# Last stage of a graph kernel: block numbers loaded into registers between other instructions, and gather indices staged by another engine

## What was changed

The eight block numbers of a group are no longer loaded in two portions of four behind the two `lo_hot` instructions, but in portions of two, two and four behind selections 1, 3 and 5 of the weights. VectorE's copy of two index columns into `idx_now` is gone; SyncE moves them with a DMA of its own, after the gathers that read the old ones have landed, ahead of every second load of rows. GpSimd waits for that DMA's semaphore.

```diff
+LOADED_AFTER = {1: 2, 3: 2, 5: 4}
@@ -362,7 +363,7 @@
         rden_flipped = sem("rden_flipped")
         rden_taken = sem("rden_taken")
         rden_out = sem("rden_out")
-        idx_ready = sem("idx_ready")
+        idx_in = sems("idx_in", 2)
         rden_in = sems("rden_in", 2 * FETCHES)
         rden_ready = sem("rden_ready")
         lo_in = sems("lo_in", 2)
@@ -571,10 +572,22 @@
 
             for q in range(QUADS):
                 load_quad(q, 0)
+            def stage_fetch(h, group):
+
+                sp.dma_start(idx_now[:, h * FETCHES:(h + 1) * FETCHES],
+                             src_t[:, ds(group * HALF + LOOKS, FETCHES)]).then_inc(idx_in[h], 16)
+
+            for h in range(2):
+                stage_fetch(h, h)
             sp.wait_ge(rden_taken, 1)
             sp.dma_start(table_r.rearrange("(h p) o -> h (p o)", p=P), rden_rows).then_inc(rden_out, 16)
             with sp.Fori(0, TURNS - 1) as i:
                 for q in range(QUADS):
+                    if q % 2 == 0:
+                        for k in range(FETCHES):
+                            sp.wait_ge(rden_in[q // 2 * FETCHES + k], 16 * (i + 1))
+                        stand_alone(sp)
+                        stage_fetch(q // 2, 2 * i + q // 2 + 2)
                     sp.wait_ge(rows_used, USED + LAYER_B * T + i * TPI + (q + 1) * QUAD)
                     stand_alone(sp)
                     load_quad(q, i + 1)
@@ -688,9 +701,9 @@
                     pool.tensor_scalar(hot[:, j, :], iota_f[:, :], rel_now[:, t:t + 1], weight[:, t:t + 1],
                                        ALU.is_equal, ALU.mult).then_inc(hot_pool, 1)
 
-            def fetch_half(group, h):
-
-                pool.wait_ge(idx_ready, group + 1)
+            def fetch_half(lap, h):
+
+                pool.wait_ge(idx_in[h], 16 * (lap + 1))
                 stand_alone(pool)
                 for k, j in enumerate(FETCHED):
                     pool.indirect_dma_start(out=rden_e[:, h * HALF + j:h * HALF + j + 1], out_offset=None, in_=table_r,
@@ -699,11 +712,11 @@
 
             pool.wait_ge(rden_out, 16)
             for h in range(2):
-                fetch_half(h, h)
+                fetch_half(0, h)
             with pool.Fori(0, TURNS - 1) as i:
                 for h in range(2):
                     weigh_half(i, h)
-                    fetch_half(2 * i + h + 2, h)
+                    fetch_half(i + 1, h)
             for h in range(2):
                 weigh_half(TURNS - 1, h)
 
@@ -1465,9 +1478,6 @@
             own.add(dve.tensor_single_scalar(hi_t.bitcast(i32), src_t[:, :], 7, ALU.logical_shift_right))
             own.wait()
             dve.tensor_copy(hi_t, hi_t.bitcast(i32)).then_inc(hi_ready, 1)
-            for h in range(2):
-                dve.tensor_copy(idx_now[:, h * FETCHES:(h + 1) * FETCHES],
-                                src_t[:, h * HALF + LOOKS:(h + 1) * HALF]).then_inc(idx_ready, 1)
             dve.wait_ge(den_added, 8 + T + TPI + 1)
             own.add(dve.tensor_scalar(rden, den_ps, float(np.finfo(np.float32).tiny), None, ALU.max))
             own.wait()
@@ -1489,29 +1499,28 @@
             dve.wait_ge(hi_ready, 1)
             dve.wait_ge(exp_kept, TURNS + 1)
 
-            def hot_lo(s, group, lap, added_next=None):
+            def hot_lo(s, group, lap):
 
                 dve.wait_ge(lo_in[s], 16 * (lap + 1))
-                windows = []
                 for q in range(LO_HOTS):
                     e0, e1 = q * QUAD * P, min((q + 1) * QUAD, LOOKS) * P
                     dve.tensor_scalar(lo_hot[:, s, e0:e1], lo_row[:, s, e0:e1], node_c[:, 0:1], None,
                                       ALU.is_equal).then_inc(lo_hot_ready, 1)
-                    if added_next is not None:
-                        windows += load_windows(added_next * HALF + q * QUAD, DVE_E, QUAD)
-                return windows
-
-            def weights_of(s, group, lap, more):
+
+            def weights_of(s, group, lap, added_next=None):
 
                 here = slice(s * HALF, (s + 1) * HALF)
                 dve.wait_ge(hot_act, len(HOT_ACT) * (group + 1))
                 dve.wait_ge(hot_pool, len(HOT_POOL) * (group + 1))
                 dve.tensor_copy(rel_2[:, :, here], rel_both[:, :, ds(group * HALF, HALF)])
                 dve.wait_ge(looked_up, group + 1)
+                windows = []
                 for j in LOOKED:
                     of = ps[4 + 2 * s + j // QUAD][:, (j % QUAD) * HI:(j % QUAD + 1) * HI]
                     ins = dve.scalar_tensor_tensor(chosen[:, j, :], iota_f[:, 0:HI], hi_t[:, ds(group * HALF + j, 1)], of,
                                                    ALU.is_equal, ALU.mult, accum_out=rden_e[:, s * HALF + j:s * HALF + j + 1])
+                    if added_next is not None and LOADED_AFTER.get(j):
+                        windows += load_windows(added_next * HALF + len(windows), DVE_E, LOADED_AFTER[j])
                 own.add(ins)
                 given = exp_both[:, :, ds(TPI + group * HALF, HALF)]
                 dve.lower_ap(given)
@@ -1520,9 +1529,7 @@
                 own.wait()
                 dve.tensor_tensor(weight_2[:, :, here], rden_e[:, here].rearrange("p (o t) -> p o t", o=1).to_broadcast([P, 2, HALF]),
                                   given, ALU.mult).then_inc(weight_ready, 1)
-                if more:
-                    first = (group + 2) * HALF + LOOKS
-                    dve.tensor_copy(idx_now[:, s * FETCHES:(s + 1) * FETCHES], src_t[:, ds(first, FETCHES)]).then_inc(idx_ready, 1)
+                return windows
 
             def add_half(turn, h, windows):
                 group = 2 * turn + h
@@ -1532,23 +1539,21 @@
 
             hot_lo(0, 0, 0)
             hot_lo(1, 1, 0)
-            weights_of(0, 0, 0, True)
+            weights_of(0, 0, 0)
             hot_lo(0, 2, 1)
             with dve.Fori(0, TURNS - 2) as i:
                 own.enter(i, 2)
                 for h in range(2):
-                    weights_of(1 - h, 2 * i + h + 1, i + h, True)
-                    windows = hot_lo(1 - h, 2 * i + h + 3, i + 1 + h, 2 * i + h)
+                    windows = weights_of(1 - h, 2 * i + h + 1, i + h, 2 * i + h)
+                    hot_lo(1 - h, 2 * i + h + 3, i + 1 + h)
                     add_half(i, h, windows)
                 own.leave(TURNS - 2)
-            weights_of(1, GROUPS - 3, TURNS - 2, True)
-            windows = hot_lo(1, GROUPS - 1, TURNS - 1, GROUPS - 4)
+            windows = weights_of(1, GROUPS - 3, TURNS - 2, GROUPS - 4)
+            hot_lo(1, GROUPS - 1, TURNS - 1)
             add_half(TURNS - 2, 0, windows)
-            weights_of(0, GROUPS - 2, TURNS - 1, False)
-            add_half(TURNS - 2, 1, load_windows((GROUPS - 3) * HALF, DVE_E))
-            weights_of(1, GROUPS - 1, TURNS - 1, False)
-            for h in range(2):
-                add_half(TURNS - 1, h, load_windows((GROUPS - 2 + h) * HALF, DVE_E))
+            add_half(TURNS - 2, 1, weights_of(0, GROUPS - 2, TURNS - 1, GROUPS - 3))
+            add_half(TURNS - 1, 0, weights_of(1, GROUPS - 1, TURNS - 1, GROUPS - 2))
+            add_half(TURNS - 1, 1, load_windows((GROUPS - 1) * HALF, DVE_E))
             dve.wait_ge(bank_free, HALF + T)
 
             for k in range(BLOCKS + 1):
```

## The computation

```python
def _L1_gnn_ref(h, w, a, src, dst):
    hij = jnp.concatenate([h[src], h[dst]], axis=-1)
    exp_e = jnp.exp(jnp.matmul(jax.nn.leaky_relu(jnp.matmul(hij, w), 0.2), a))
    denom = jax.ops.segment_sum(exp_e, src, num_segments=N)
    att = exp_e / denom[src]
    return jax.ops.segment_sum(h[src] * att, dst, num_segments=N)
x = _layernorm(x + _L0_gnn_ref(...))           # three layers of summed neighbours and a small MLP
x = _layernorm(x + _L1_gnn_ref(x, w, a, src, dst))
```

## The kernel as it stood

| what | us |
|---|---|
| time, median of 3 (lowest, highest) | 11959.1 (11954.2, 11974.33) |
| the profiled execution, its time / its span | 11938.03 / 11936.3 |
| busy over the span: PE, DVE, ACT, POOL | 5257.0, 4945.7, 1502.5, 7317.2 |
| busy from 10700 to 11800 us (last stage): PE, DVE, ACT, POOL | 742.71, 910.99, 716.34, 821.49 |

### One profiled run, no edit

How to read it: one execution, slowest core, us unless ns; L and a number is a source line. 1 busy time by engine, 2 the same in 40 slices (tenths; PEclk the granted TensorE clock), 3 DMA queues, 4 the chain that set the end, 5 groups by cost and what they waited for, 6 DMA issues and landing times.

```text
span 11936.3 us, 135511 instructions
## 1 busy us (share of the span) xinstructions
PE 5257.0 (44%) x28366; PEld 4683.3 (39%) x28367; DVE 4945.7 (41%) x15679; ACT 1502.5 (13%) x4582; POOL 7317.2 (61%) x7786
## 2 busy tenths in 40 slices
PE   2333333343333333343333333565555566666665
PEld 2222222232222222332222222555455555556665
DVE  2222222232222222332222232554455555568888
ACT  0000000010000000000000000111111111126666
POOL 5666666656666666656666666455555555557776
PEclk6555555565555555555555555777777777778887
DMA  2111111121111111121111111344444444444444
GB/s 75 45 45 45 45 45 45 45 57 45 45 44 45 44 45 45 44 62 45 45 45 45 45 45 45 109 133 124 124 127 129 127 137 134 130 125 123 123 123 120
DMA packets 948880, 915.97 MB, mean 77 GB/s; under 512 B 268320, under 2 KB 785291, under 8 KB 948806
## 3 DMA queue, kind: packets, MB, share of 16 engines
q0 software_dynamic: 253760, 548.48, 16.6%
q1 hardware_dynamic: 629652, 264.39, 8.1%
q10 hardware_dynamic: 65426, 102.64, 3.0%
HBM read 769.30 MB, written 143.80 MB: 76 GB/s over the span
## 4 chain that ended last, share of the span: by engine, by line
another core or an unknown queue 44%; issue 17%; DVE 17%; PE 13%; DVEq 6%; POOL 2%; ACT 1%; DMA 1%; ACTq 0%; POOLq 0%; SPq 0%
DVE agg L1286 6%; PE psum L971 5%; DVEq L400 4%; DVE agg L1274 3%; PE psum L1054 3%; PE psum L1069 2%; PE psum L1072 2%; POOL rows L638 2%; DVE big L1513 2%; DVE work L1393 1%; DVE work L1400 1%; DVEq L1265 1%; DVE hot L1257 1%; DVE work L1390 1%
## 5 line engine op out<-in xcount | busy, mean ns | idle before, releaser
L971 PE MATMUL psum<-rows,hot 128*128 128x128 f32 x9984 | 2478.5, 423 | 4887.7 <-DVE agg L1286 3008.0
L638 POOL DMA_INDIRECT rows<-table_g,idx_now x3328 | 3141.0, 944 | 1875.3 <-issue 1075.4
L971 PEld LDWEIGHTS psum<-rows,hot 128*128 128x128 f32 x9984 | 2121.4, 309 | 5244.7 <-issue 4510.0
L1286 DVE TENSOR_TENSOR agg<-agg,psum 128x128 f32 x4992 | 1428.5, 286 | 5194.0 <-remote 4668.8
L638 POOL DMA_INDIRECT rows<-table_p,idx_now x1664 | 1620.2, 974 | 1343.6 <-SPq L514 864.5
L638 POOL DMA_INDIRECT rows<-in_x,idx_now x1664 | 1572.5, 945 | 879.9 <-issue 480.9
L1054 PE MATMUL psum<-work 128*128 128x98 f32 x3360 | 693.0, 374 | 1017.8 <-issue 511.8
L1054 PEld LDWEIGHTS psum<-work 128*128 128x128 f32 x3360 | 634.6, 282 | 1074.3 <-issue 540.1
L1069 PE MATMUL psum<-big,work 128*128 x3328 | 841.5, 340 | 154.6 <-DVE work L1417 110.4
L1257 DVE TENSOR_TENSOR hot<-psum,rel_both 128x512 f32<-128x512 f32 x1248 | 851.1, 682 | 0.2
L1072 PE MATMUL psum<-rows,ident 128*128 128x129 f32 x3328 | 800.7, 328 | 60.9 <-issue 54.7
(11 more groups left out here) (159 smaller groups left out, 4400.0 us busy)
## 6 DMA issues: line engine op xcount, KB each, us to landing
x_of<-rows SPq DMA_DIRECT2D x416, 256.0 KB
rows<-x_of SPq DMA_DIRECT2D x416, 256.0 KB
rows<-table_g,idx_now POOLq DMA_INDIRECT x3328
work<-rel_rows ACTq DMA_DIRECT2D x208, 256.0 KB
big<-lo_rows ACTq DMA_DIRECT2D x208, 192.0 KB
rows<-in_x,idx_now POOLq DMA_INDIRECT x1664
rows<-table_p,idx_now POOLq DMA_INDIRECT x1664
idx_now<-src_t SPq DMA_DIRECT2D x832, 4.0 KB
```

The costliest lines, as they stand in the source:

```text
L638: pool.indirect_dma_start(out=slots[:, slot, 0:wide], out_offset=None, in_=table, in_offset=bass.IndirectOffsetOnAxis(ap=idx_now[:, at:at ...
L971: ins = pe.matmul(ps[q][:, (t % QUAD) * D:(t % QUAD + 1) * D], hot[:, t % HALF, :], row_of(t, D), start=True, stop=True)
L1286: dve.tensor_tensor(to, to, ps[q][:, (j % QUAD) * D:(j % QUAD + 1) * D], ALU.add).then_inc(added[j], 1)
```

## On the chip

Run time went up by 0.81%.

The kernel became slower. Ten runs of the changed kernel had a median of 12048.69 us (11999.23 to 12080.06), ten of the kernel before 11951.85 us (11924.47 to 11975.86). The ratio is 1.0081, with a 95% interval from 1.0063 to 1.0099, about 97 us. The profiled execution has a span of 12013.1 us, against 11936.3 before.

A forecast was written before the change was run, and what follows sets the result against it. The prediction took VectorE to bound the last stage: 0.72 us a group goes and 0.47 us comes, net 0.25 us, 52 us of 11959, giving 11907 us, with a range of 11845 to 11950.

The forecast's parts named there:

- VectorE bounds the last stage and waits only for its own sequencer: Last stage: VectorE takes 208 groups in 1213.9 us, 5.84 us each, and idles inside a group only for its sequencer.
- What was to go: VectorE, each group: gaps ahead of second lo_hot (0.16 us) and additions (0.43), plus index copy 0.13; together 0.72 us, 149 us.
- What was to come: VectorE, each group: three partly hidden loads instead of two, leaving gaps of about 0.15, 0.12 and 0.2 us, 0.47 in all.
- The second part of the same step: Last of the three forecast gaps, straight ahead of the weights: a load of four takes 0.342 us, leaving about 0.2 us.
- the prediction's own sum: Per group on VectorE: 0.72 us goes, 0.47 us comes, net gain 0.25 us, 52 us of 11959.
- The way to the other side: SyncE's index DMA lands late every turn, delaying GpSimd: 0.6 us a group, 124 us, about 12031 us; slower by over 0.2%: 0.10.
- GpSimd's room: Last stage: GpSimd waits for VectorE's weights up to 1.2 us a group, so it can absorb some lateness.

## Looking back

### Why the prediction was wrong

The prediction was 11907 us, 52 us less than the 11959 us of the kernel before; the kernel became 97 us slower. The main cause of the slowdown is that VectorE's sequencer now loads a group's eight block numbers in three portions, and that each of the two loads of two numbers takes 0.53 us, where a load of four takes 0.34 and the selection ahead covers only 0.24. With the loads moved and cut in this way, the copy on VectorE kept and no new DMA, the kernel took 11985.18 us against 11861.26, ratio 1.0106. With the whole change but two loads of four numbers between the selections, it took 11840.43 us against 11861.26, ratio 0.9978.

- **That VectorE bounds the last stage and waits only for its own sequencer: right.** Every experiment that added sequencer work between its instructions lengthened the group by about as much.
- **What was to go, 0.59 us in two gaps and 0.13 us of a copy: right in size.** The idle time ahead of the lo_hots and the additions fell by 115.1 us in 208 groups, 0.55 us a group. The copy's 0.13 us was real only where its replacement came in time. With the indices staged by SyncE and the loads at their old place, the ratio was 0.9999, as GpSimd waited 2.2 us for the index DMA in every second group. Issued one group earlier in SyncE's order, the same DMA gave 0.9971.
- **What was to come, 0.47 us in three gaps left by loads that the selections hide only in part: the step that failed.** It measured 1.17 us: 0.82 ahead of the selections, where 0.27 was forecast, and 0.35 ahead of the weights, where 0.20 was. The first part came from one number: a load of two was put at 0.22 us, on the line through four (0.34 us) and eight (0.59 us, read from TensorE's queue; VectorE's own take 0.60), and takes 0.53 us. Upwards that line holds: it gives 1.09 us for sixteen numbers, and the loads of sixteen in the three-layer part of the kernel before take 1.10. Below four it doesn't, and the trace of the kernel before had a sign of it: its one load of a single number on VectorE, near the start of the program, took 0.56 us. A portion of two is dearer than one of four in either place it was tried: with one load of four cut in two at the old place, the kernel took 12033.35 us in one run, against 11861.26.
- The second part of the same step: the load behind selection 5 took the 0.34 us that was assumed, and still left 0.35 us idle. In the changed kernel the load starts about as its selection starts, the selection covers 0.24 us (the prediction took about 0.31), and address arithmetic and the wait ahead of the weights follow the load. With two loads of four the first of them, behind selection 1, left 0.25 us idle in about half of the groups.
- With the measured sizes the prediction's own sum comes near the outcome: 1.17 - 0.55 - 0.13 is 0.49 us a group, 102 us.
- **The way to the other side that it named was not the one taken.** It was the late index DMA, which it expected to be in time or late by less than GpSimd's room. In the changed kernel GpSimd waited for it 1.7 us in 1150, but that was luck, as the groups had become 0.46 us longer (6.30 us). With the staging alone (5.83 us a group) and with two loads of four (5.75) it was late in every second group, so at the predicted speed, about 5.59 us a group, it would probably have been late too.

The Trainium skill, "DMA: Bandwidth & Descriptors", section "Latency and other measured facts", gives a `tensor_load` a floor of about 600 ns, which the compiler amortizes by unrolling four times. By that figure of the Trainium skill three loads instead of two would be an estimated 0.6 us more. The traces agree in this: 0.53 + 0.53 + 0.34 = 1.40 us instead of 0.68, 0.72 more. The floor itself doesn't agree: the loads of four numbers took 0.34 us and those of two 0.53, and the measurement decides.

### What to carry to other kernels

Count the loads into registers before the values: here one load of two numbers cost more than one of four. Each stands in the engine's sequencer, and an engine that is short of work ahead pays for it, less the instruction that covers it. Before loads are cut into smaller portions, measure the small portion; a cost taken from a line through larger ones can be wrong by more than a factor of two. And a DMA that replaces a copy on the busiest engine has to be issued early enough for the faster kernel: in the slower one it looked free, in the faster one it ate the gain, and one group (two loads of rows) earlier was enough.

### What was not expected of the hardware

- A load of one or two numbers into VectorE's registers takes longer than one of four: 0.56 us for one number (one record), 0.53 for two, 0.34 for four. From four upwards the time rises, 0.60 for eight and 1.10 for sixteen. Why four is the cheapest no run here shows. The loads of one and of sixteen numbers, in the kernel before:

```profile
L1156 DVEq TENSOR_LOAD <-unordered x1: 560/560/560, 30.7 to 30.7; - x1
L400 DVEq TENSOR_LOAD <-tile_win x163: 1096/1100/2128, 110.3 to 3984.0; - x163
```

- The same small DMA, 1.0 KB in the same queue, landed in 1.8 to 2.8 us in the changed kernel, and it seems to have taken up to 3.9 us where the groups were shorter. What in the queue or the engines lengthened it wasn't taken apart.
- In the stretch of the last stage TensorE was granted 0.80 of its full clock after the change (10648 to 11958 us), 0.86 before (10668 to 11882), and was busy for 956 instead of 821 us, for the same matmuls (7028 and 7036 records). After the change VectorE waited for it 1.5 us ahead of its additions, so this isn't the cause of the longer stage. What lowered the clock no run here isolates.
